# A gated attention and mixture-of-experts kernel: separate rings for rows and results, and another order of the work around the last tile

## The diff under test

The rows' ring gets 17 slots of its own and the results' ring 8; the weights' ring stays at 9. SyncE loads the rows of all first-chunk units before the weights from unit 9 on. For the second chunk, four units' weights are loaded ahead of rows instead of two, and ScalarE's own queue loads the rows of the first three units. The unit that tile 15's step had as its third is now a ninth unit in `drain`. In `drain` the context and output of tile 15 stand ahead of `group_rows`, its router rows and logits ahead of a unit, and its norm and scatter on GpSimd ahead of stores. The block of `IDLE_LAST` matmuls on `warm_bf` at the end of `drain` shrinks from 10 to 4.

```diff
-RING = 9
+
+RING, ROWS, OUTS = 9, 17, 8
 
 WIDE = 8
 
-AHEAD = 2
+AHEAD = (2, 4)
+
+FIRST_ROWS = 3
...
-IDLE_LAST = 10
+IDLE_LAST = 4
 IDLE_STEP = 14
 IDLE_LOAD = 10
 
-BESIDE = {13: 3, 14: 3, 15: 3, 16: 4, 17: 4}
-
-
-OWN_AFTER = {8: (10, 11, 12), 10: (13,), 13: (14,), 16: (15,)}
+BESIDE = {13: 3, 14: 3, 15: 2, 16: 4, 17: 4, 18: 1}
+
+
+OWN_AFTER = {8: (10, 11, 12), 11: (13,), 14: (14,), 16: (15,)}
...
-        xs_ring = sb("xs_ring", [P, RING, RW])
+        xs_ring = sb("xs_ring", [P, ROWS, RW])
...
-        y_sb = sb("y_sb", [P, TURN, D])
+        y_sb = sb("y_sb", [P, OUTS, D])
...
+                self.row_slot, self.row_uses = n % ROWS, n // ROWS + 1
+                self.turn, self.turns = n % OUTS, n // OUTS
...
-            def load_weights(u, blk):
+            def load_weights(u):
                 size = SIZES[u.chunk]
                 if u.n >= RING:
                     sp.wait_ge(y_ready, u.n - RING + 1)
+                blk = block_of(sp, u)
                 e = nc.s_assert_within(blk // size - blk // (E_N * size), min_val=0, max_val=E_N - 1)
                 sp.dma_start(w_ring[:, u.slot, :], t["w"][bass.ds(e, 1), :, :].rearrange("a p n -> (a p) n")
                              ).then_inc(w_in[u.slot], 16)
 
-            def load_rows(u, blk):
-                if u.n >= RING:
-                    left = u.n - RING
-                    sp.wait_ge(stored[left % TURN], 16 * (left // TURN + 1))
-                sp.dma_start(xs_ring[:, u.slot, :], t["xs"][u.chunk][bass.ds(blk * P, P), :]).then_inc(xs_in[u.slot], 16)
+            def load_rows(u):
+                if u.n >= ROWS:
+                    left = Unit(u.n - ROWS)
+                    sp.wait_ge(stored[left.turn], 16 * (left.turns + 1))
+                sp.dma_start(xs_ring[:, u.row_slot, :], t["xs"][u.chunk][bass.ds(block_of(sp, u) * P, P), :]
+                             ).then_inc(xs_in[u.row_slot], 16)
+
+            def rows_landed(ch):
+                for par in range(2):
+                    sp.wait_ge(scattered[ch][par], 16 * sum(k % 2 == par for k in range(STARTS[ch], STARTS[ch + 1])))
...
-            for ch in range(CHUNKS):
-                sp.wait_ge(blocks_ready, ch + 1)
-                for n in range(UNIT0[ch], UNIT0[ch] + AHEAD):
-                    load_weights(Unit(n), block_of(Unit(n)))
-                for par in range(2):
-                    sp.wait_ge(scattered[ch][par], 16 * sum(k % 2 == par for k in range(STARTS[ch], STARTS[ch + 1])))
-                for n in range(UNIT0[ch], UNIT0[ch] + AHEAD):
-                    load_rows(Unit(n), block_of(Unit(n)))
-                for n in range(UNIT0[ch] + AHEAD, UNIT0[ch + 1]):
-                    blk = block_of(Unit(n))
-                    load_rows(Unit(n), blk)
-                    load_weights(Unit(n), blk)
-                    for k in OWN_AFTER.get(n, ()):
-                        store_own(k)
-            for i in range(TURN):
-                sp.wait_ge(stored[i], 16 * len(range(i, UNIT0[-1], TURN)))
+            first, last = [[Unit(n) for n in range(UNIT0[ch], UNIT0[ch + 1])] for ch in range(CHUNKS)]
+            sp.wait_ge(blocks_ready, 1)
+            for u in first[:AHEAD[0]]:
+                load_weights(u)
+            rows_landed(0)
+            for u in first[:AHEAD[0]]:
+                load_rows(u)
+            for u in first[AHEAD[0]:RING]:
+                load_rows(u)
+                load_weights(u)
+            for u in first[RING:]:
+                load_rows(u)
+            for u in first[RING - 1:]:
+                if u.n >= RING:
+                    load_weights(u)
+                for k in OWN_AFTER.get(u.n, ()):
+                    store_own(k)
+            sp.wait_ge(blocks_ready, 2)
+            for u in last[:AHEAD[1]]:
+                load_weights(u)
+            rows_landed(1)
+            for u in last[FIRST_ROWS:AHEAD[1]]:
+                load_rows(u)
+            for u in last[AHEAD[1]:]:
+                load_rows(u)
+                load_weights(u)
+            for i in range(OUTS):
+                sp.wait_ge(stored[i], 16 * len(range(i, UNIT0[-1], OUTS)))
...
             def drain():
-                u, v = beside(TILES), beside(TILES + 1)
+                late = beside(TILES) + beside(TILES + 1) + beside(TILES + 2)
                 for left in beside(TILES - 1)[2:]:
                     place(left)
                 scatter(TILES - 2)
-                place(u[0])
                 rsqrt_second(TILES - 1)
-                place(u[1])
-                place(u[2])
+                place(late[0])
                 scatter(TILES - 1)
-                for late in u[3:] + v:
-                    place(late)
+                for u in late[1:]:
+                    place(u)
...
-                act.wait_ge(h_mm, u.n - TURN + 1)
+                act.wait_ge(h_mm, max(u.n - TURN + 1, UNIT0[-2]))
...
-                if u.n >= TURN:
-                    act.wait_ge(stored[u.n % TURN], 16 * (u.n // TURN))
-                nc.scalar.activation(y_sb[:, u.n % TURN, :], y, ACT.Copy, scale=xs_ring[:, u.slot, SHARE:SHARE + 1]).then_inc(y_ready, 1)
+                if u.turns:
+                    act.wait_ge(stored[u.turn], 16 * u.turns)
+                nc.scalar.activation(y_sb[:, u.turn, :], y, ACT.Copy, scale=xs_ring[:, u.row_slot, SHARE:SHARE + 1]).then_inc(y_ready, 1)
...
+            def load_rows(u):
+                left = Unit(u.n - ROWS)
+                act.wait_ge(stored[left.turn], 16 * (left.turns + 1))
+                act.dma_start(xs_ring[:, u.row_slot, :], t["xs"][u.chunk][bass.ds(block_of(act, u) * P, P), :]
+                              ).then_inc(xs_in[u.row_slot], 16)
+
             def drain():
                 a, r = TILES - 1, TILES - 2
-                u, v = beside(TILES), beside(TILES + 1)
+                u, v, w = beside(TILES), beside(TILES + 1), beside(TILES + 2)
                 unit_hidden(u[0])
                 normalise_own(r)
                 exponentials(a)
                 router_rows(r)
                 unit_hidden(u[1])
                 router_exponentials(r)
+                context(a)
+                slot_and_share(r)
+                unit_hidden(u[2])
                 group_rows(TILES + 1)
-                context(a)
-                unit_hidden(u[2])
-                slot_and_share(r)
                 unit_hidden(u[3])
                 normalise_own(a)
                 router_rows(a)
                 unit_hidden(v[0])
                 router_exponentials(a)
+                slot_and_share(a)
                 unit_hidden(v[1])
-                slot_and_share(a)
                 unit_hidden(v[2])
+                group_rows(TILES + 2)
+                act.wait_ge(blocks_ready, 2)
+                for par in range(2):
+                    act.wait_ge(scattered[1][par], 16 * sum(k % 2 == par for k in range(STARTS[1], TILES)))
+                for unit in units_after()[:FIRST_ROWS]:
+                    load_rows(unit)
                 unit_hidden(v[3])
+                unit_hidden(w[0])
...
                 unit_bias(u[3])
                 unit_bias(v[0])
                 route(a)
-                unit_out(u[3])
                 own_share(a)
                 slots(a)
                 dispatch(chunk_of(a))
+                unit_out(u[3])
                 unit_bias(v[1])
                 unit_out(v[0])
                 unit_bias(v[2])
                 unit_out(v[1])
                 unit_bias(v[3])
                 unit_out(v[2])
+                unit_bias(w[0])
                 unit_out(v[3])
+                unit_out(w[0])
...
+                u_t, v_t, w_t = late_rows(TILES), late_rows(TILES + 1), late_rows(TILES + 2)
+                u_done, v_done, w_done = groups(TILES), groups(TILES + 1), groups(TILES + 2)
                 unit_hidden(u[0], u_t[0], u_done)
                 probabilities(a, 0)
                 own_rows(r)
@@ -1246,25 +1282,28 @@
                 late_out(u[0])
                 values(a)
                 rank(r)
+                unit_hidden(u[2], u_t[2], u_done)
+                context_rows(a)
+                output(a)
                 group_rows(TILES + 1)
-                context_rows(a)
-                unit_hidden(u[2], u_t[2], u_done)
-                output(a)
                 late_out(u[1])
                 unit_hidden(u[3], u_t[3], u_done)
                 late_out(u[2])
+                own_rows(a)
+                logits(a)
                 unit_hidden(v[0], v_t[0], v_done)
-                own_rows(a)
+                rank(a)
                 late_out(u[3])
-                logits(a)
                 unit_hidden(v[1], v_t[1], v_done)
-                rank(a)
                 late_out(v[0])
                 unit_hidden(v[2], v_t[2], v_done)
                 late_out(v[1])
+                group_rows(TILES + 2)
                 unit_hidden(v[3], v_t[3], v_done)
                 late_out(v[2])
+                unit_hidden(w[0], w_t[0], w_done)
                 late_out(v[3])
```

(42 more changed lines are left out.)

## What the kernel has to compute

```python
scores = jnp.einsum('bhsd,bhnd->bhsn', Q, K) / SCALE
topk_scores, topk_indices = jax.lax.top_k(scores, k)
sparse_weights = jax.nn.softmax(topk_scores, axis=-1)
...
context = jnp.einsum('bhsk,bhskd->bhsd', sparse_weights, sel_V)
...
probs = jax.nn.softmax(logits, axis=-1)
sel = jnp.argmax(probs, axis=-1)
...
for e in range(n_experts):
    h = jax.nn.relu(xt @ w1[e] + b1[e])
    y = h @ w2[e] + b2[e]
    m = (sel_t == e).astype(xt.dtype) * wgt_t
    out = out + m[:, None] * y
...
x = x + jnp.tanh(g_xattn[0]) * _L0_xattn_ref(_layernorm(x, axis=-1), ...)
x = x + jnp.tanh(g_ffn[0]) * _L0_ffn_ref(_layernorm(x, axis=-1), ...)
```

## Where the time went without the edit

| what | before |
|---|---|
| time, median of 3 | 310.62 us (308.73 to 310.71) |
| the profiled execution's time | 312.29 us |
| its span | 310.5 us |
| TensorE matmul busy | 267.7 us (86%) |
| VectorE busy | 239.0 us (77%) |
| GpSimd busy | 182.5 us (59%) |
| ScalarE busy | 134.3 us (43%) |
| `w_ring` loads, issue to landing | 4.5 us |
| `xs_ring` loads, issue to landing | 3.6 us |
| `out` adding stores, issue to landing | 3.8 us |

### Its profile

How to read it: one execution, slowest core, us unless ns; L and a number is a source line. 1 busy time by engine, 2 the same in 40 slices (tenths; PEclk the granted TensorE clock), 3 DMA queues, 4 the chain that set the end, 5 groups by cost and what they waited for, 6 DMA issues and landing times.

```text
span 310.5 us, 7066 instructions
## 1 busy us (share of the span) xinstructions
PE 267.7 (86%) x1867; PEld 193.2 (62%) x1888; DVE 239.0 (77%) x1498; ACT 134.3 (43%) x388; POOL 182.5 (59%) x194
## 2 busy tenths in 40 slices
PE   5798988989798999989999879979789688799980
PEld 2364564647464664746556465968779588589880
DVE  4998999999999999999999999897994224113320
ACT  2444432435333333534424243756646345246650
POOL 5385546566565465554655635578695435827864
PEclk9579999999999999999999999989988987959997
DMA  7999400000000000000000057945265621799950
GB/s 211 349 392 380 129 12 3 18 19 2 18 2 18 3 18 15 6 18 2 18 1 21 9 175 233 334 121 146 41 171 147 160 84 14 208 303 276 260 139 0
DMA packets 20062, 34.74 MB, mean 112 GB/s; under 512 B 4400, under 2 KB 13360, under 8 KB 20016
## 3 DMA queue, kind: packets, MB, share of 16 engines
q1 hardware_dynamic: 14752, 31.71, 31.6%
q0 software_dynamic: 4832, 2.13, 4.9%
q10 hardware_dynamic: 432, 0.39, 0.4%
HBM read 21.60 MB, written 13.53 MB: 113 GB/s over the span
## 4 chain that ended last, share of the span: by engine, by line
DVE 40%; PE 21%; issue 18%; DMA 9%; SPq 3%; ACT 3%; POOL 3%; DVEq 1%; POOLq 1%
DVE ranks L758 20%; DVE drop L924 5%; PE ps_att L1176 4%; DMA out<-y_sb,xs_ring 4%; DMA xs_ring<-xs 4%; PE ps_p L1146 3%; PE ps_h L1088 3%; DVE pairs L747 3%; PE ps_p L1023 2%; DVE limit L915 2%; PE ps_s L1061 2%; DVE hi L744 2%; DMA x_all<-in_x 2%; POOL out L429 1%; PE ps_yx L1094 1%
## 5 line engine op out<-in xcount | busy, mean ns | idle before, releaser
L1023 PE MATMUL ps_p<-warm_bf 128*128 128x512 bf16 x322 | 77.7, 381 | 1.6 <-issue 1.0
L429 POOL DMA_INDIRECT out<-y_sb,xs_ring x30 | 48.6, 1620 | 21.4 <-issue 14.4
L448 POOL TENSOR_TENSOR rest<-pairs,top_mark 128x512 f32<-128x512 f32 x32 | 39.4, 1231 | 30.5 <-DVE top_mark L766 30.5
L1023 PEld LDWEIGHTS ps_p<-warm_bf 128*128 128x128 bf16 x336 | 31.2, 98 | 32.4 <-issue 2.0
L758 DVE MAX8 ranks<-rest 128x8 f32<-128x32 f32 x512 | 50.5, 175 | 0.0
L758 DVE MAX8 ranks<-pairs 128x8 f32<-128x32 f32 x512 | 50.3, 175 | 0.0
L440 POOL TENSOR_TENSOR z_sb<-s_sb,row_max 128x1024 f32<-128x1024 f32 x16 | 30.4, 1903 | 12.5 <-DVE chosen L858 12.5
L414 POOL TENSOR_TENSOR seen<-seen,chosen 128x8 bf16<-128x8 bf16 x16 | 15.5, 968 | 27.5 <-DVE slot_terms L796 27.5
L1176 PEld LDWEIGHTS ps_att<-vb,p_t 128*128 128x128 f32 x256 | 30.5, 192 | 1.3
L1176 PE MATMUL ps_att<-vb,p_t 128*128 128x18 f32 x256 | 29.9, 260 | 0.0
L1146 PE MATMUL ps_p<-const,z_sb 128*128 128x128 f32 x128 | 24.7, 287 | 3.9 <-DVEq L790 3.9
(11 more groups left out here) (156 smaller groups left out, 503.6 us busy)
## 6 DMA issues: line engine op xcount, KB each, us to landing
w_ring<-in_w SPq DMA_DIRECT2D x30, 578.0 KB, 4.5
xs<-blank SPq DMA_DIRECT2D x1, 5200.0 KB, 16.0
xs<-blank SPq DMA_DIRECT2D x1, 3120.0 KB, 24.9
xs_ring<-xs SPq DMA_DIRECT2D x30, 65.0 KB, 3.6
out<-x SPq DMA_DIRECT2D x16, 64.0 KB, 1.5
xs<-blank SPq DMA_DIRECT2D x2, 455.0 KB, 20.4
x_all<-in_x SPq DMA_DIRECT2D x1, 768.0 KB, 6.3
out<-y_sb,xs_ring POOLq DMA_INDIRECT x30, 3.8
```

The costliest lines, as they stand in the source:

```text
L429: nc.gpsimd.indirect_dma_start(t["out"], bass.IndirectOffsetOnAxis(xs_ring[:, u.slot, PLACE:PLACE + 1].bitcast(U32), 0), y_sb[:, turn, :], ...
L448: nc.gpsimd.tensor_tensor(rest[:, rows, :], pairs[:, par, rows, :], top_mark[:, rows, :], ALU.subtract).then_inc(removed, 1)
L1023: nc.tensor.matmul(bank, warm_bf[:, 0:P], warm_bf[:], start=True, stop=True)
```

## A guess before measuring

GpSimd's adding stores were taken to bind: from a scatter at 257.5 us, 1.3 us for it and 20 steps of about 1.9 put the last store at 296.8 instead of 304.87, 8 us less; forecast 302.5 us, range 298.5 to 307.5.

## On the chip

New time over old: 0.9868, so faster.

The changed kernel takes 306.03 us (median of 4, 305.18 to 306.43) against 310.31 us (median of 4, 308.73 to 310.71) for the kernel before. The ratio is 0.9868, with a 95% interval of 0.9826 to 0.9909: 1.3% faster. Medians are over all executions of a kernel, ratios leave out those in which the chip was in its slower state.

What follows compares the result with a forecast made beforehand.

Steps and rivals of the forecast that it cites:

- stores held the row loads: Last 70 us: row loads waited for result stores, one of 5.44 us; 17 row and 8 result slots remove this.
- The last scatter 6 us earlier: Last tile's scatter on GpSimd: about 6 us earlier than 263.56 us, near 257.5, by rings and the norm ahead of units.
- The first late rows about 7 us earlier: Second chunk's first row loads, which took 4.37 us from 268.49 us before: to come about 7 us earlier.
- ScalarE issuing the first rows saves well under 1 us: Second chunk's first three row loads, issued by ScalarE: a saving of well under 1 us.
- The adding stores at 1.9 us bind from the last scatter on: GpSimd after the last scatter: 21 adding stores, about 1.9 us apart when fed, set the end.
- the strongest way to a slower kernel: ScalarE waits for the scatter before two units' casts; without an earlier norm, the end is near 313 us; slower: 0.04.
- DMA at 0.99 busy and 273 GB/s allows no further gain: Last stretch: DMA, with weight bytes unchanged, lets the end move only by the loads' earlier release, 6 to 8 us.
- the forecast 296.8: Last adding store on GpSimd: predicted at 296.8 us instead of 304.87, 8 us less.

## Review

### Why the prediction was right in its direction and nearly twice too large

The prediction was 302.5 us with a range of 298.5 to 307.5 us and 0.87 for faster by over 1%. The measured time is 306.03 us, 1.3% faster, inside the range; the gain is 4.3 us where 8 were forecast.

**The main cause of the gain.** The prediction said that stores held the row loads, and that the larger rings free them. That holds and is the main cause of the measured outcome: the kernel before with nothing but 17 row slots and 8 result slots took 306.21 us against 309.7 us, a ratio of 0.987 (0.979 to 0.995), where the whole change has 0.9868. The row loads' waits for stores, 14.6 us in five waits before, are 0.5 us in the change. What the rest of the change adds to the rings nearly cancels in the traces: against the rings alone the last scatter comes 4.7 us earlier, 5.3 us more pass from it to the second chunk's first unit, and 1.9 us are won behind that.

**The last scatter 6 us earlier.** It came 7.3 us earlier, from 263.56 to 256.29. With the rings alone it came only 2.6 us earlier, which is no more than two traces can differ by chance, and with the order alone, rings put back, 5.4 us. This step was right, and it is mostly the order's share. But an earlier scatter was not worth its size: with the order and ScalarE's loads on small rings the kernel took 313.31 us, slower than before, as ScalarE stood 8.20 us until slots came free.

**The first late rows about 7 us earlier.** This is the step that failed. The first unit of the second chunk started only 3.2 us earlier (270.05 against 273.26), because from scatter to first unit 13.8 us passed instead of 9.7. The prediction moved the rows by as much as the scatter and put nothing for what stands ahead of them and of TensorE's first use. Two holds stood there. One is ScalarE, which waited for the scatter and issued three loads ahead of two casts that TensorE needed: TensorE stood still for 3.56 us, and this is the hold on the chain that ended last. The other is the four loads of 578 KB ahead of or beside the rows, where there had been two. With ScalarE's casts put first, TensorE waited 2.96 us for the rows instead, and the kernel took 306.48 us. With all loads moved back to SyncE and the block number read once per unit, two units' weights ahead gave 9.6 us from scatter to first unit and 303.13 us. Four ahead gave 12.8 us and 305.94 us, with TensorE waiting 3.62 us for rows. Between their traces, whose spans differ by 4.3 us, 2.6 us stood already at the scatter and are chance, 3.2 us came between scatter and first unit and are the effect, and 1.4 us of it were lost behind that. The 4.37 us that the prediction took for a row load from the old trace held in both (4.3 us from issue to use); it was the issue that came late, 5.85 us behind the first weights instead of 2.65.

**ScalarE issuing the first rows saves well under 1 us.** It saves nothing that the runs show. TensorE's stop of 3.56 us came from it, but that time was lost in either case: with four weights ahead and one read per unit, the kernel took 304.84 us with ScalarE's three loads and 305.94 us with all loads on SyncE, within the noise of each other. The prediction named ScalarE's wait ahead of two casts as the strongest way to a slower kernel, but only together with a scatter that isn't earlier, and put nothing for it in its sum; the wait came, and the scatter was earlier all the same. ScalarE issued the first row load 2.7 us earlier in the change than with the casts put first (260.04 against 262.77), and yet the median landing took 6.9 us instead of 4.9. The Trainium skill, "DMA: Bandwidth & Descriptors", under "Issuing engines are not separate DMA queues", says that transfers from all issuing engines run on the same 16 DMA engines and interleave, so that a second issuer saves only its own issue time. The trace agrees: 2.0 of the 2.7 us won at the issue were lost again at the landing.

**The adding stores at 1.9 us bind from the last scatter on.** They did not bind throughout. From 257.61 to 298.37 us the 21 stores ran 2.04 us apart, with 2.68 us of idle time before the second chunk's first. With two weights ahead they ran without a gap from 255.06 to 284.66 us, 1.85 us apart. The step was right where the stores were fed, but another wait came first. The 20 steps took 40.8 us instead of 38, and the scatter was 1.2 us earlier than forecast, so the last store started at 298.37, 1.6 us behind the forecast 296.8.

**DMA at 0.99 busy and 273 GB/s allows no further gain.** This was wrong, without weight for the sum. A full share was not a full rate even in the kernel before, which moved 326 GB/s between 275 and 280 us at a share of 0.98. In the change the engines moved 270 and 242 GB/s between 270 and 280 us at 0.93 and 0.95; with the block number read once per unit they moved 347 and 333 at 1.06, and the kernel took 304.84 us. SyncE's own instructions had set the pace: 2.6 us per unit in the change, which reads the number twice, and 2.0 with one read. A unit's 643 KB at these steps make about 250 and 320 GB/s, an estimate from the loads' sizes. The kernel before had one read as well, so the second read is a cost that the change brought with it, and the prediction left it out.

**From span to time.** The last store missed its forecast by 1.6 us, and the time its by 3.5. The other 2 us are arithmetic. The last store's 304.87 us was read from an execution of 312.29 us, and the forecast is 8 us below the 310.6 us of the median; 8 us below 312.29 would have been 304.2. It comes to the same that 296.8 us and the 5.6 us that follow the last store's start make a span of 302.4, while the time is about 2 us above the span (312.29 against 310.5 before, 306.14 against 304.0 after).

**What the clock did.** In the change the granted clock averaged 0.66 between 265 and 270 us, behind the 3.56 us stop, and it was 0.50, the lower of its two levels (1.2 and 2.4 GHz), from 266 to 268 us. In the kernel before it was 0.50 from 273.2 to 277.2 us, behind a wait of 2.40 us for rows, so the low clock fell on the second chunk's first units there. With two weights ahead, where TensorE waited 0.42 us for rows, it was 1.00 in every 5 us from 250 to 290 us. A wait thus cost more than its own length: eight matmuls took 1.9 to 2.05 us at the low level and 1.06 to 1.13 us at the full one.

**What stays open.** Whether ScalarE's loads without their waits, with two weights ahead, would differ from SyncE's was not tried. Nor were the ninth late unit, the shorter block of `IDLE_LAST` matmuls, the rows' ring or the results' ring tried by themselves.

### What to carry to other kernels

Give a ring the length of the longest time that its slots are held, per tensor: here rows were held until a store had landed, while weights were free much earlier. Before large loads are issued ahead, see what small load stands behind them in the issuing queue and who waits for it. Before an engine that computes is given loads to issue, see what stands behind them in its program. A full DMA share is not a full rate: look at the step between issues, and at what the issuing engine does in it.

### What was not expected of the hardware

- A DMA share near 1.0 went with anything from 242 to 347 GB/s in these kernels' last stretch: 242 GB/s at 0.95 between 275 and 280 us and 280 GB/s at 1.03 between 280 and 285 us in the change, 347 GB/s at 1.06 between 270 and 275 us with one read of the block number per unit.
- One register read from on-chip memory (a TENSOR_LOAD of 0.27 us with the register work behind it) costs SyncE about 0.6 us of issue time: 2.6 us per unit with two reads against 2.0 with one. This set the pace of the loads.
- A stop of 2.4 to 3.6 us in TensorE's work was followed by eight matmuls in 1.9 to 2.05 us instead of 1.06 in four kernels: the change (3.56 us of waiting), the change with ScalarE's casts put first (2.96), the one with four weights ahead by SyncE alone (3.62), and the kernel before (2.40). The Trainium skill, "TensorE: Matmul & The Clock Gate", under "What's actually happening", describes a gate that passes 1.2 or 2.4 GHz by how busy the array has been; the trace's two durations for the same eight matmuls agree with these two levels.
